# Eight shared-expert blocks around the expert tiles: five ahead and three behind

### Which function is being tuned?

```python
shared = new_gelu(xf @ Wfc_s + bfc_s) @ Wproj_s + bproj_s
probs = jax.nn.softmax(xf @ Wr, axis=-1)
topk_p, topk_i = jax.lax.top_k(probs, TOP_K)
topk_p = topk_p / jnp.sum(topk_p, axis=-1, keepdims=True)
gate = gate.at[jnp.arange(N)[:, None], topk_i].add(topk_p)
for e in range(N_EXPERTS):
    h = new_gelu(xf @ Wfc[e] + bfc[e]) @ Wproj[e] + bproj[e]
    routed = routed + h * gate[:, e:e + 1]
return shared + routed
```

### What does the change do?

Five blocks stay ahead of the tiles and three (5, 6, 7) go behind the last one. The four lists of tokens come in a row after block 4, and the ranking comes after block 1 instead of block 0. On VectorE the slots are given after the sums of blocks 0 and 1, the sum of block 5 stands ahead of the first step of the next stage and those of 6 and 7 behind it. On GpSimd the split of block 5 follows the gathers, and those of 6 and 7 stand ahead of the fetch of the expert rows. On ScalarE the GELU of block 5 follows the last tile, and those of 6 and 7 follow the casts of the next stage's weights. The late blocks use other PSUM banks for their results, the shared expert's fine weights and its bias row have buffers of their own, and the bias row is filled by one more small transfer.

```diff
--- before.py
+++ after.py
@@ -58,6 +58,7 @@
 BCOL = BIAS // P
 ID0 = 2048.0
 CHUNKS = 4
+FRONT = 5
 PER = ROUTED // CHUNKS
 
 ARENA2 = -(-(6 * NT * NE + 9 * NT + NT * NE // 2 + 2 * NE * (NT + 1) + 4 * NE + 2 * NT * NE + 4 * ROUTED
@@ -304,7 +305,8 @@
             xp = sb2("xp", [P, 2, BLK], F32R)
             w1_coarse = sb2("w1_coarse", [P, EXP, HID], F32R)
             xsT = sb2("xsT", [P, 2, 2, P], F32R)
-            spare = sb2("spare", [P, 8192 + UNITS * 512 - ARENA2 - 2 * BLK - EXP * HID - 4 * P])
+            ws_fine = sb2("ws_fine", [P, HID], F32R)
+            spare = sb2("spare", [P, 8192 + UNITS * 512 - ARENA2 - 2 * BLK - EXP * HID - 4 * P - HID])
             w1_fine = sb2("w1_fine", [P, EXP, HID], F32R)
             w2 = sb2("w2", [P, EXP, HC, D])
         w1p = (w1_coarse, w1_fine)
@@ -346,6 +348,7 @@
         at_tile = pieceS(ROUTED * TCOLS // 2, F16).rearrange("p (k t) -> p k t", k=ROUTED)
         xs = pieceS(4 * D).rearrange("p (r d) -> p r d", r=4)
         ys = pieceS(3 * D).rearrange("p (r d) -> p r d", r=3)
+        shared_row = pieceS(D // 2, BF16)
         at_lane = arenaC[:, :].bitcast(F16).rearrange("p (k t) -> p k t", k=ROUTED)
         QK = arenaA3[:, :].rearrange("p (r k c t) -> p r k c t", r=2, k=2, c=8)
         stack = arenaA[:, :].bitcast(BF16).rearrange("p (r k h t) -> p r k h t", r=4, k=2, h=8)
@@ -565,6 +569,9 @@
             sp.dma_start(bscr.rearrange("s (p n) -> p s n", p=P), bparts[:, :, :]).then_inc(bscr_out, 16)
             sp.wait_ge(bscr_out, 16)
             sp.dma_start(brow[0:NS, :], bscr).then_inc(brow_in, 16)
+
+            sp.wait_ge(shared_zeroed, 1)
+            sp.dma_start(shared_row[0:NS, :], bscr[:, NE * (HID + D):]).then_inc(brow_in, 16)
 
             sp.wait_ge(xn_kept, B)
             for q in range(4):
@@ -838,10 +845,17 @@
             pe.wait_ge(av_copied, 2 * B)
             pe.wait_ge(ln_step, 5 * B)
 
+            def shared_bank(n):
+                return bank[(4 if n < FRONT else 6) + n % 2]
+
             def shared_up(n):
                 pe.wait_ge(xp_done, 2 * n + 2)
                 if n == 0:
                     pe.wait_ge(w1_fined, 1)
+                if n == FRONT:
+                    pe.wait_ge(t_gelu, TILES)
+                    pe.wait_ge(t_hT, TILES)
+                    pe.wait_ge(y_done, TILES)
                 for c in range(HC):
 
                     wait(pe, sgelu_done, n * HC + c - 3)
@@ -849,7 +863,8 @@
 
                         pe.wait_ge(gate_step, 2)
                     for k, (v, u) in enumerate(PRODUCTS):
-                        last = nc.tensor.matmul(bank[c][:, :], w1p[v][:, NE, c * P:(c + 1) * P], xp[:, u, :],
+                        w = ws_fine[:, c * P:(c + 1) * P] if v else w1_coarse[:, NE, c * P:(c + 1) * P]
+                        last = nc.tensor.matmul(bank[c][:, :], w, xp[:, u, :],
                                                 start=(k == 0), stop=(k == 2))
                     last.then_inc(sup_ready, 1)
 
@@ -858,10 +873,10 @@
 
                 wait(pe, sacc_done, n - 1)
                 if n == 0:
-                    pe.wait_ge(brow_in, 16)
+                    pe.wait_ge(brow_in, 32)
                 for i in range(TBK):
-                    out = bank[4 + n % 2][:, i * D:(i + 1) * D]
-                    nc.tensor.matmul(out, ones_b[:, :], brow[:, NE * (HID + D):], start=True, stop=False,
+                    out = shared_bank(n)[:, i * D:(i + 1) * D]
+                    nc.tensor.matmul(out, ones_b[:, :], shared_row, start=True, stop=False,
                                      skip_group_check=True)
                     for c in range(HC):
                         last = nc.tensor.matmul(out, hidS[:, n % 2, c, i * P:(i + 1) * P], w2[:, NE, c, :],
@@ -927,17 +942,20 @@
                                             start=False, stop=(c == HC - 1), skip_group_check=True)
                 last.then_inc(t_down, 1)
 
-            shared_up(0)
-            for n in range(NBLK):
-                if n + 1 < NBLK:
-                    shared_up(n + 1)
-                shared_down(n)
-                if n == 0:
-                    rank_tokens()
-                if 2 <= n < 2 + CHUNKS:
-                    list_tokens(n - 2)
-
-            pe.wait_ge(sacc_done, NBLK)
+            def shared(first, end):
+                shared_up(first)
+                for n in range(first, end):
+                    if n + 1 < end:
+                        shared_up(n + 1)
+                    shared_down(n)
+                    if n == 1:
+                        rank_tokens()
+
+            shared(0, FRONT)
+            for q in range(CHUNKS):
+                list_tokens(q)
+
+            pe.wait_ge(sacc_done, FRONT)
             pe.wait_ge(w1_fined, EXP)
             pe.wait_ge(tab_ready, 1)
             turn_rows(0)
@@ -952,6 +970,7 @@
                 if k > 0:
                     expert_down(k - 1)
             expert_down(TILES - 1)
+            shared(FRONT, NBLK)
 
 
             def transpose_sum(b):
@@ -1318,8 +1337,8 @@
                     dve.wait_ge(x1_out[n // 2], 16)
                 dve.wait_ge(sdown_ready, n + 1)
                 x = X[:, n * TBK:(n + 1) * TBK, :]
-                nc.vector.tensor_tensor(x, bank[4 + n % 2][:, :].rearrange("p (t d) -> p t d", d=D), x,
-                                        op=ALU.add).then_inc(sacc_done, 1)
+                nc.vector.tensor_tensor(x, bank[(4 if n < FRONT else 6) + n % 2][:, :]
+                                        .rearrange("p (t d) -> p t d", d=D), x, op=ALU.add).then_inc(sacc_done, 1)
 
             slots = [0]
 
@@ -1377,16 +1396,15 @@
 
             dve.wait_ge(xn_kept, B)
             shared_sum(0)
+            shared_sum(1)
             give_slots()
-            shared_sum(1)
             for q in range(CHUNKS):
                 mark(q)
-                shared_sum(q + 2)
+                if q + 2 < FRONT:
+                    shared_sum(q + 2)
             give_experts()
             dve.wait_ge(ids_ready, CHUNKS)
             nc.vector.tensor_scalar(idx[:, :], bank[6][:, 0:TCOLS], ID0, None, ALU.add).then_inc(idx_ready, 1)
-            for n in range(CHUNKS + 2, NBLK):
-                shared_sum(n)
 
             def split_rows(k):
                 dve.wait_ge(t_xtr, k + 1)
@@ -1564,7 +1582,10 @@
                         add_bias3(nxt, j - 8)
                 if prev.valid():
                     residual3(prev)
+            shared_sum(FRONT)
             cosformer(Batch(-1, 2))
+            for n in range(FRONT + 1, NBLK):
+                shared_sum(n)
             before_values()
             over_sequences(dve, -1, cosformer, end=B)
 
@@ -1751,7 +1772,7 @@
             act.wait_ge(gate_step, 2)
             nc.scalar.activation(prb2, probs, ACT.Exp).then_inc(gate_exp, 1)
 
-            for n in range(NBLK):
+            def shared_gelu(n):
                 for c in range(HC):
                     act.wait_ge(sup_ready, n * HC + c + 1)
                     if c == 0:
@@ -1759,6 +1780,9 @@
                         wait(act, sdown_ready, n - 1)
                     nc.scalar.activation(hidS[:, n % 2, c, :], bank[c][:, :], ACT.Gelu_apprx_tanh,
                                          bias=b1[:, 0, c:c + 1]).then_inc(sgelu_done, 1)
+
+            for n in range(FRONT):
+                shared_gelu(n)
 
             def copy_result(k):
                 act.wait_ge(t_down, k + 1)
@@ -1774,10 +1798,13 @@
                 if k > 0:
                     copy_result(k - 1)
             copy_result(TILES - 1)
+            shared_gelu(FRONT)
 
             act.wait_ge(w3_in, 13 * 16)
             for k, w in enumerate((wq, wk, wv)):
                 nc.scalar.activation(wqkv[0][:, k, :], w[:, :], ACT.Copy).then_inc(w_coarse, 1)
+            for n in range(FRONT + 1, NBLK):
+                shared_gelu(n)
             def copy_sum(b):
                 act.wait_ge(c_xT, b.count(1, 1))
                 at = b.count(S)
@@ -1931,7 +1958,8 @@
             def fine(experts):
                 for k in experts:
                     pool.wait_ge(w1_split, 1 if k == NE else k + 2)
-                    nc.gpsimd.tensor_tensor(w1_fine[:, k, :], w1[:, k, :], w1_coarse[:, k, :].bitcast(F32),
+                    out = ws_fine[:, :] if k == NE else w1_fine[:, k, :]
+                    nc.gpsimd.tensor_tensor(out, w1[:, k, :], w1_coarse[:, k, :].bitcast(F32),
                                             op=ALU.subtract).then_inc(w1_fined, 1)
 
 
@@ -1939,6 +1967,8 @@
             keep(Batch(0, B - 2).plus(0))
             pool.wait_ge(sc_ready, UNITS * B)
             pool.wait_ge(max_ready, UNITS * B)
+            pool.wait_ge(av_ready, 4 * B)
+            nc.gpsimd.memset(shared_row, 0.0).then_inc(shared_zeroed, 1)
             pool.wait_ge(xT_copied, BLK // S)
             split_block(0)
             fine([NE])
@@ -1949,7 +1979,7 @@
             fine(range(0, 4))
             split_block(2)
             fine(range(4, NE))
-            for n in range(3, NBLK):
```

(5 more changed lines are left out.)

### Where does the old version spend its time?

One profiled execution on the slowest core, in us unless ns is written; L12 is line 12 of the kernel. 1 busy time (PEld: TensorE's weight loads), 2 busy tenths in 40 slices (PEclk: granted clock), 3 DMA queues, 4 the chain that ended last, 5 costly groups with the idle time before them and its releaser, 6 DMA issues.

```text
span 1290.8 us, 27473 instructions
## 1 busy us (share of the span) xinstructions
PE 1088.3 (84%) x9696; PEld 808.5 (63%) x9696; DVE 743.2 (58%) x1769; ACT 420.6 (33%) x887; POOL 455.5 (35%) x865
## 2 busy tenths in 40 slices
PE   3588888888898999997499999989998999997885
PEld 2245555546687777776367677667776767765664
DVE  3578888861783444443245665556565555554576
ACT  1156666663432222222332222222222222210431
POOL 2167767764633334331522111212222222100343
PEclk7689999995799999999799999999999999998997
DMA  5655444413202111112100000000000000000001
GB/s 110 156 121 126 93 88 87 83 18 97 66 1 67 48 46 46 47 46 60 54 18 7 5 8 10 10 10 10 9 9 11 9 10 9 2 1 1 1 25 41
DMA packets 56413, 53.74 MB, mean 42 GB/s; under 512 B 8089, under 2 KB 47257, under 8 KB 56289
## 3 DMA queue, kind: packets, MB, share of 16 engines
q1 hardware_dynamic: 45780, 38.50, 12.9%
q0 software_dynamic: 4320, 8.86, 2.8%
q10 hardware_dynamic: 6192, 4.74, 1.4%
HBM read 36.50 MB, written 15.56 MB: 40 GB/s over the span
## 4 chain that ended last, share of the span: by engine, by line
PE 55%; DVE 21%; issue 12%; DMA 4%; ACT 4%; POOL 3%; SPq 1%; DVEq 0%; ACTq 0%; POOLq 0%
PE bank L1006 8%; PE bank L1029 6%; PE bank L984 5%; PE bank L1058 5%; PE bank L902 4%; DVE nm L1183 3%; PE bank L991 3%; PE bank L1034 3%; PE bank L1049 3%; PE bank L700 3%; PE bank L912 2%; PE bank L900 2%; DMA maxscr<-nmt 2%; DVE ET L1483 2%; ACT arenaA L1806 2%
## 5 line engine op out<-in xcount | busy, mean ns | idle before, releaser
L1483 DVE TENSOR_TENSOR ET<-bank,dtab 128x512 f32<-128x512 f32 x192 | 129.7, 684 | 185.5 <-PE bank L1006 185.3
L1183 DVE TENSOR_REDUCE nm<-bank 128x2 f32<-128x512 f32 (+1 forms) x192 | 123.1, 683 | 50.2 <-PE bank L661 49.4
L984 PE MATMUL bank<-xt,wqkv 128*128 128x256 f32 x768 | 117.5, 297 | 30.9 <-ACT arenaA L1806 16.8
L1664 ACT ACTIVATE ET<-bank 128x512 f32<-128x512 f32 x192 | 110.3, 597 | 96.1 <-PE bank L680 94.7
L1795 ACT ACTIVATE arenaB<-bank 128x512 f32<-128x512 f32 x64 | 38.4, 600 | 293.7 <-PE bank L1034 278.7
L1006 PE MATMUL bank<-arenaA 64*128 64x128 f32 (+1 forms) x1024 | 109.8, 343 | 21.8 <-DVE ET L1483 21.8
L984 PEld LDWEIGHTS bank<-xt,wqkv 128*128 128x128 f32 x768 | 98.7, 192 | 46.9 <-ACT arenaA L1806 24.1
L1405 DVE COPY arenaB<-bank 128x512 f32<-128x512 f32 x71 | 49.1, 692 | 121.0 <-PE bank L912 121.0
L1969 POOL DMA_INDIRECT spare<-x,idx x71 | 67.3, 948 | 130.7 <-PE bank L890 125.1
L1006 PEld LDWEIGHTS bank<-arenaA 64*128 64x128 f32 x1024 | 75.4, 186 | 42.8 <-DVE ET L1483 17.0
L1029 PE MATMUL bank<-ET,arenaC 128*64 128x256 f32 (+1 forms) x1024 | 99.4, 337 | 0.0
(11 more groups left out here) (211 smaller groups left out, 2267.5 us busy)
## 6 DMA issues: line engine op xcount, KB each, us to landing
scr<-arenaC SPq DMA_DIRECT2D x16, 384.0 KB, 3.0
arenaA<-scr SPq DMA_DIRECT2D x32, 192.0 KB
y<-spare SPq DMA_DIRECT2D x71, 64.0 KB, 1.7
arenaA<-scr SPq DMA_DIRECT2D x32, 128.0 KB
w<-in_w ACTq DMA_DIRECT2D x16, 256.0 KB, 5.0
arenaC<-in_xT SPq DMA_DIRECT2D x16, 128.0 KB, 2.8
arenaA<-scr SPq DMA_DIRECT2D x32, 64.0 KB
x<-X SPq DMA_DIRECT2D x4, 512.0 KB, 5.4
```

Source lines behind the costliest of these rows:

```text
L984: last = nc.tensor.matmul(ps[:, k * S:(k + 1) * S], wqkv[v][:, k, j * P:(j + 1) * P], x[:, u, :], start=(n == 0), stop=(n == 2))
L1183: nc.vector.tensor_reduce(out, bank[2 + i % 2][:, :].rearrange("p (h k) -> p h k", k=keys), axis=AX.X, op=ALU.max, negate=True).then_inc(m ...
L1483: nc.vector.tensor_tensor(ET3[:, j, :].rearrange("p (h q) -> p h q", h=shape[1]), bank[2 + j % 2][:, :].rearrange("p (h q) -> p h q", h=sh ...
L1664: nc.scalar.activation(ET[:, 3 * g + u, :], bank[i % 2][:, :], ACT.Exp, scale=DK0 ** -0.5).then_inc(exp_done, 1)
```

### What were the times without the change?

| | us |
|---|---|
| median of 3 runs | 1293.07 |
| lowest and highest | 1292.2, 1300.33 |
| the profiled execution | 1292.55 |
| its span in the trace | 1290.8 |
| TensorE (PE) busy | 1088.3 (84%) |
| VectorE (DVE) busy | 743.2 (58%) |
| ScalarE (ACT) busy | 420.6 (33%) |
| GpSimd (POOL) busy | 455.5 (35%) |
| 365 to 395 us: PE busy of 30 | 30.0, granted clock 1.00 |
| 412 to 604 us (tile loop): PE busy of 192 | 173.44, granted clock 1.00 |
| 604 to 628 us: PE busy of 24 | 3.85, granted clock 0.66 |

### What was expected?

TensorE's shared blocks were taken to set the pace before the tiles, and GpSimd's late fetch to hold TensorE after them. From 1293 us, 5 gained ahead and 10 lost behind gave about +5: 1298 us, range 1291 to 1303.

### What happened to the run time?

About level: a run takes 0.39% more time than it did.

The changed kernel took 1301.36 us (median of 20 runs, 1296.98 to 1307.57) against 1295.67 us of the kernel before in the same number of runs: ratio 1.0039, 95% interval 1.0022 to 1.0056, that is some 5 us slower. The difference came as forecast in direction and size (+5 us). The time itself lies 3 us above the forecast 1298, which was added up from 1293, while the kernel before took 1295.67 in the longer series.

A forecast was written before the change was run, and what follows sets the result against it.

The forecast's parts named there:

- 6 us gained, less 1 to 2: Before the tiles: first tile starts near 392.5 instead of 398.85, less 1 to 2 us if idle TensorE starts at low clock.
- about 10 us lost: Behind the last tile: fetch 8 us later, then down-projections of blocks 6 and 7 hold the first transposes nearly 2 us more.
- The late fetch: After the last tile: GpSimd's splits of blocks 6 and 7 move the expert-row fetch from 610.45 to about 618.2, 8 us later.
- The blocks vanish in the gap: Strongest other way, behind the last tile: fetch held up far less, only the front's 6 us remain, 1287 us; no separate chance given.
- VectorE's pace ahead of the tiles: Before the tiles: slots start about 6 us later, four marks of some 5 us wait little, indices perhaps 1 us sooner.

The follow-up runs named there:

- three of its variants with the same front: Changed kernel with late blocks left out (0.9928); with late splits made during the tile loop (1.0026); with those splits, transposes ahead of two down-projections and block 6's GELU earlier (0.9973).
- the three variants in which TensorE worked on a block until just before the first tile: Changed kernel with seven blocks ahead, lists behind block 5 (0.9986); also ranking behind block 0 (0.9937); eight ahead in that order (0.9992).

### Why was the prediction right?

The change made the kernel some 5 us slower (ratio 1.0039, interval 1.0022 to 1.0056), because the three blocks behind the last tile delay the next stage by more than the earlier start of the tiles gives back: the first projection came 32.6 us after the last tile instead of 20.4, a loss of 12.2 us, and the last tile ended 2.7 us sooner after the first up-projection in the changed kernel's trace, about 5 us sooner in three of its variants with the same front. The prediction was 5 us lost, from 10 lost behind and 5 gained ahead. In the traces the two parts add up to 9.5 us, or to 7 with the front of these variants, not to the 5 that were timed. What makes up for the rest is not known, and so it is partly luck that the forecast sum met the timed difference so closely. Point by point:

- **The front, "6 us gained, less 1 to 2".** The first tile was forecast to start 60.9 us after the first up-projection (392.5 - 331.56), and its rows were turned after 60.91. Two errors cancelled in that. The first gather came 3.2 us sooner instead of 1, and it took 5.6 us instead of 2.7 from its issue to the turn: I had taken the landing time of the last of four gathers of another stage for that of a first one. Of the 6.4 us by which the turn came sooner than before, the tiles gave back 3.7 (71 in 213.2 instead of 209.5 us): TensorE, idle for most of 20 us before, ran the first 12 us of tiles at a mean granted clock of 0.57. In three variants with the same front the tiles took 210.9 to 211.0 us, so 1 to 2 was a fair middle, and the rest is how long the low level happened to last. That the clock is the reason is borne out by the three variants in which TensorE worked on a block until just before the first tile: 209.3 to 209.5 us, as before the change, with the granted clock at 1.00 over the first 12 us. With three blocks left out altogether, the front alone made the kernel faster (ratio 0.9928).
- **The rear, "about 10 us lost".** It was 12.2. The fetch of the expert rows moved from 2.8 to 12.5 us after the last tile, 9.7 instead of 8 us, because one up-projection, after TensorE had waited 2.07 us for a split, ran at a granted clock of 0.64 in 4.61 us and not in 2.8. The first transposes came another 1.8 us later, as forecast, and between them and the projection 0.65 us were added. The low clock is chance here too: with the ranking put back behind block 0, and the same order behind the tiles, that up-projection took 3.01 us and the projection came after 31.0 us.
- **The late fetch as the main cause of it.** This is the step that was only half right. I put 8 of the 10 us down to the fetch held up behind the splits, and 2 to TensorE. As a sum along the stages that is what the trace shows. As a cause it isn't: the rows from the late fetch were ready 2.1 us before TensorE, which still had the last down-projection to do, came to them. With the splits made during the tile loop the fetch started 2.4 us after the last tile, and the first projection still came 30.9 us after it (ratio 1.0026, not to be told from the change itself). Only when the transposes also went ahead of the last two down-projections, and one GELU ahead of the next stage's weight casts, did it come after 24.5 us (ratio 0.9973). The splits and TensorE's own order were two delays of nearly the same length side by side. Taking away the first alone gave back 1.7 us in the trace. The second alone was not tried; with the rows ready only 2.1 us before TensorE came to them, it could hardly give back more than that.
- **"The blocks vanish in the gap", the strongest other way, 1287.** It didn't happen with three blocks. It happens with one: seven blocks ahead and one behind brings the first projection 21.3 us after the last tile. The front's gain is then gone too (first gather after 58.9 us), unless ranking and lists move forward as well; with both the kernel took 1288.78 us, ratio 0.9937 (0.9912 to 0.9962). The same order with all eight blocks ahead gave 0.9992, so the late block is worth having, one at a time.
- **VectorE's pace ahead of the tiles.** Ranking one block later cost about 3 us of gather time, not the 6 by which the slots start later, since the slots then ran clear of GpSimd's weight splits (8.4 instead of 11 us).

### What carries over to other kernels?

A gap on one engine is room for work only if the work needs nothing from the engine that makes the gap: before moving work into it, list what each moved step puts in front of the next stage's first instruction on every in-order engine, and expect to have to clear them all before the time moves. When two delays of about the same length run side by side, the chain of waits ends with the one that was last, and taking away the other alone gives back almost nothing (here 1.7 us of a fetch that was 9.7 us late). Fill a gap with as much as surely fits, and look again at the place the work came from: TensorE, left idle there, started the tiles at a lower clock (0.57 over 12 us in one trace).

### What did the runs show of the hardware?

- TensorE's granted clock after a long wait: 0.57 over the first 12 us of tiles in one trace of the changed kernel, while the variant with the late blocks left out was back at 1.00 within 5 us of its first tile (392 to 400 us: 1.00, first turn at 387.14), after a like wait. The Trainium skill, "TensorE: Matmul & The Clock Gate", section "What's actually happening", says that the count of matmuls at the low rate varies from run to run for one kernel. No kernel was traced twice here, so no run shows that for one kernel; the traces of these two, whose programs are alike up to the last tile, fit it, at 213.2 and 211.0 us for the same 71 tiles.
- VectorE beside GpSimd: one step of a mark, a multiply with both inputs in SBUF, took 2.31 us during a split on GpSimd and 1.37 us without. The Trainium skill, "SBUF — State Buffer", section "Who interferes with whom", says that such an instruction contends with GpSimd's reads and that one of the two waits for the other; the durations agree: GpSimd's step took 2.26 us instead of 1.27 at the same time. Such pairs made the early ranking worth 2.9 us and not 6 (the slots took 11 instead of 8.4 us), and with seven blocks ahead they made two of the four marks 1.4 us longer.
- With 40 matmuls more ahead of the tiles, the one trace has two further idle entries of 1.68 us on TensorE some 450 and 600 us later, in a loop that was left as it was. What causes them is open.
